# Multi-head attention layers: the small stages share the score banks, and the weighted sum goes ahead of the half unit of the maxima

## The edit

The small stages ("riders") leave the third bank of M. They are written in blocks of 128 columns behind the 384 score columns of the banks S (two blocks with scores 0, the third with scores 1), and ScalarE takes them out behind the two exponentials. What needs further arithmetic goes through a ring of three buffers (`stage`) to GpSimd, which now does the normalising product, the residual addition and the values' bias; VectorE keeps the maxima, the reciprocal and the layer-norm statistics. The scores of the step behind a rider wait until all of it has been taken. Every step now has one whole and one half, in the order: whole, rider and scores 0, rider and scores 1, weighted sum, half. The items of the first round run over four banks, taken by ScalarE. The single-head layers are not touched.

```diff
+    assert 2 * NU == 3 * T
     FINISH_STEP = 11
+    PRE_STEPS = T + T - 1 - FINISH_STEP
+    PRE_ROWS = T + 3
+    def half_of(i):
+        return 3 * (i // 2) + 1, i % 2
+    def whole_of(i):
+        return 3 * (i // 2) + 2 * (i % 2)
+    DEN_STEP, WIDEN_STEP, Y_STEP, TR_STEP = 2, 5, 8, 14
+    ITEM_STEPS = (6, 10, 16)
...
-    def small_at(n, kt):
+    def rider(n, kt):
         if kt == DEN_STEP and n:
             return "den", n - 1
         if kt == WIDEN_STEP and n:
             return "wide", n - 1
         if kt == Y_STEP and n and n % GROUPS == 0:
             return "y", n - 1
+        if kt == TR_STEP and n + 1 < N:
+            return "rows", n + 1
         if item_at(n, kt):
             return "item", item_at(n, kt)
-        return None
...
-        return None
-    PRE_STEPS, AHEAD = 24, 1
-    PRE = [[("A", take("A")), ("B", take("B"))] for _ in range(PRE_STEPS)]
-    WORK = {}
-    for n in range(N):
-        for kt in range(T):
-            small = small_at(n, kt)
-            target = NU * (n + 1) + NU * (kt + T - FINISH_STEP) / T
-            row = [("A", take("A"))]
-            if small:
-                row.append(small)
-                if N * NU - len(todo) < target + AHEAD:
-                    row += [("A", take("A")), ("B", take("B"))]
-            elif kt == TR_STEP and n + 1 < N:
-                row += [("rows", n + 1), ("B", take("B"))]
-            else:
...
+            def normalise(m):
+                user = "wide", m
+                pool.wait_ge(*left(user))
+                nc.gpsimd.tensor_tensor(o_norm[:, m % GROUPS, :], o_sb[:], stage[:, STAGE_NO[user] % STAGES, :],
+                                        ALU.mult).then_inc(stage_used, 1)
+            def residual(m):
+                user = "y", m
+                r, qc, _ = place(m)
+                b = r % NB
+                x_chunk = X[:, b * T + qc * QT:b * T + (qc + 1) * QT, :].rearrange("p t c -> p (t c)")
+                pool.wait_ge(*left(user))
+                nc.gpsimd.tensor_tensor(x_chunk, stage[:, STAGE_NO[user] % STAGES, :], x_chunk, ALU.add).then_inc(x_updated, 1)
...
             def part(r, kind, c):
-                n = kq_no(r, kind, c)
+                n, user = kq_no(r, kind, c), ("item", (r, kind, c))
                 parts = (k_part if kind == "K" else q_part)[:, :, c * QC:(c + 1) * QC]
-                pool.wait_ge(item_out, item_no((r, kind, c)) + 1)
+                of = stage[:, STAGE_NO[user] % STAGES, :]
...
+            def values(r, c):
+                layer, user = r // NB, ("item", (r, "V", c))
+                pool.wait_ge(*left(user))
+                for t in range(QT):
+                    ins_ = nc.gpsimd.tensor_tensor(
+                        v[:, r % 2, c * QT + t, :, 0:DH],
+                        stage[:, STAGE_NO[user] % STAGES, t * C:(t + 1) * C].rearrange("p (h d) -> p h d", h=HEADS),
+                        bv[:, layer, :].rearrange("p (h d) -> p h d", h=HEADS), ALU.add)
+                ins_.then_inc(stage_used, 1)
...
+            def take_narrow(kind, m):
+                if kind == "rows":
+                    if m:
+                        act.wait_ge(rows_placed, m * 16 * NPART * 2)
+                    nc.scalar.copy(neg_rows[:], S[0:NPART * COMBOS, 0, RIDE:RIDE + P]).then_inc(rider_left, 1)
+                if kind == "den":
+                    if m:
+                        act.wait_ge(inv_ready, m)
+                    nc.scalar.copy(den_sb[:], S[:, 0, RIDE:RIDE + COMBOS]).then_inc(rider_left, 1)
...
+            def take(user, ride, of):
+                kind, what = user
+                if is_staged(user):
+                    out = stage[:, STAGE_NO[user] % STAGES, ride]
+                    if STAGE_NO[user] >= STAGES:
+                        act.wait_ge(stage_used, STAGE_NO[user] - STAGES + 1)
+                if kind == "item" and what[1] == "X":
+                    r, _, c = what
+                    out = xT[:, c * QC + ride.start:c * QC + ride.stop]
+                if kind == "item" and what[1] in "KQ":
+                    layer, which = what[0] // NB, "QK".index(what[1])
+                    ins_ = nc.scalar.activation(out, of, ACT.Identity, bias=head_bias[:, layer, which:which + 1],
+                                                scale=head_scale[:, layer, which:which + 1])
+                elif kind == "item" and what[1] == "X" and NORMED[what[0] // NB]:
+                    layer = what[0] // NB
+                    ins_ = nc.scalar.activation(out, of, ACT.Identity, bias=cols[:, layer, 3:4], scale=cols[:, layer, 2:3])
+                else:
+                    ins_ = nc.scalar.copy(out, of)
+                ins_.then_inc(rider_left, 1)
...
+            def take_part(user, part):
+                if user[0] in ("den", "rows"):
+                    if part == 0:
+                        take_narrow(*user)
+                elif part == 0:
+                    take(user, slice(0, 2 * P), S[:, 0:2, RIDE:RIDE + P])
+                else:
+                    take(user, slice(2 * P, 3 * P), S[:, 2, RIDE:RIDE + P])
+            act.wait_ge(scales_set, 1)
+            for i, item in enumerate(ITEMS):
+                act.wait_ge(item_ready, i + 1)
...
+            act.wait_ge(rows_ready, 1)
+            take_narrow("rows", 0)
             for n in range(N):
                 for kt in range(T):
-                    exp_tile(n, kt, 0)
-                    if kt == TR_STEP and n + 1 < N:
-                        copy_rows(n + 1)
-                    exp_tile(n, kt, 1)
+                    for hp in range(2):
+                        exp_tile(n, kt, hp)
+                        if rider(n, kt):
+                            take_part(rider(n, kt), hp)
                     if kt == 0 and n:
                         copy_out(n - 1)
...
             def invert(n):
-                dve.wait_ge(den_ready, n + 1)
-                nc.vector.reciprocal(den_inv[:], Z[:, 0:COMBOS]).then_inc(inv_ready, 1)
-            def normalise(n):
-                dve.wait_ge(wide_ready, n + 1)
-                nc.vector.tensor_tensor(o_norm[:, n % GROUPS, :], o_sb[:], Z[:, 0:QC], ALU.mult).then_inc(norm_done, 1)
-            def residual(n):
-                r, qc, _ = place(n)
-                b = r % NB
-                dve.wait_ge(y_ready, (n + 1) // GROUPS)
-                x_chunk = X[:, b * T + qc * QT:b * T + (qc + 1) * QT, :]
...
-            def take_item(r, kind, c):
-                layer = r // NB
-                dve.wait_ge(item_ready, item_no((r, kind, c)) + 1)
-                if kind == "X":
-                    out = xT[:, c * QC:(c + 1) * QC]
-                    if NORMED[layer]:
-                        ins_ = nc.vector.tensor_scalar(out, Z[:, 0:QC], cols[:, layer, 2:3], cols[:, layer, 3:4], ALU.mult, ALU.add)
-                    else:
-                        ins_ = nc.vector.tensor_copy(out, Z[:, 0:QC])
-                if kind in "KQ":
-                    n, which = kq_no(r, kind, c), "QK".index(kind)
-                    if n >= WHOLES:
-                        dve.wait_ge(low, n - WHOLES + 1)
-                    ins_ = nc.vector.tensor_scalar(unsplit[:, n % WHOLES, :], Z[:, 0:QC], head_scale[:, layer, which:which + 1],
-                                                   head_bias[:, layer, which:which + 1], ALU.mult, ALU.add)
-                if kind == "V":
-                    for t in range(QT):
-                        ins_ = nc.vector.tensor_tensor(v[:, r % 2, c * QT + t, :, 0:DH],
-                                                       Z[:, t * C:(t + 1) * C].rearrange("p (h d) -> p h d", h=HEADS),
-                                                       bv[:, layer, :].rearrange("p (h d) -> p h d", h=HEADS), ALU.add)
...
                 rooted = r + 1 < ROUNDS and NORMED[(r + 1) // NB]
                 for kt in range(T):
-                    for i, (kind, what) in enumerate(WORK[n, kt]):
-                        piece(kind, what)
-                        if i == 0 and kt == FINISH_STEP + 1 and n + 1 < N:
-                            max_finish(n + 1)
-                    if not WORK[n, kt] and kt == FINISH_STEP + 1 and n + 1 < N:
+                    s = PRE_STEPS + n * T + kt
+                    if s < N * T:
+                        max_whole(s)
+                    if kt == FINISH_STEP + 1 and n + 1 < N:
                         max_finish(n + 1)
+                    if kt == DEN_STEP + 1 and n:
+                        invert(n - 1)
+                    if s < N * T:
+                        max_half(s)
                     if rooted and k == STATS_GROUP:
                         row_stats(r + 1, kt)
...
-            def max_half(u, e):
+            def max_half(n):
+                u, e = half_of(n)
                 stacks_in(u)
-                pe.wait_ge(*bank2_free(("B", (u, e))))
+                if n:
+                    pe.wait_ge(b_done, n)
                 for mm in products(2, u, e):
                     pass
```

(229 more changed lines are left out.)

77 lines of the change are left out of this document (21 added, 56 removed).

## What the kernel has to compute

```python
xf = x.reshape(B, L, C)                       # L = 2304, C = 128
q, k, v = split(xf @ Wqkv + bqkv)             # 8 heads of 16
scores = einsum('bqhd,bkhd->bhqk', q, k) / sqrt(16)
out = einsum('bhqk,bkhd->bqhd', softmax(scores), v).reshape(B, L, C) @ Wo + bo
x = x + out                                   # layer 2: q, k, v from layernorm(x)
```

## Baseline

| what | value |
|---|---|
| time, median of 3 runs | 5186.5 us (5186.45 to 5187.72) |
| the profiled execution: its time, its span | 5187.36 us, 5185.6 us |
| PE busy over the span | 4921.5 us (95%) |
| DVE busy | 4089.4 us (79%) |
| ACT busy | 3334.6 us (64%) |
| POOL busy | 531.1 us (10%) |
| 1000 to 2000 us (multi-head): PE, DVE, ACT busy | 965.04, 923.14, 763.32 us |
| granted clock there | 1.00 |
| 4000 to 5185 us (single-head): PE, DVE, ACT busy | 1149.93, 643.79, 500.15 us |

### Profiler output for the unedited kernel

The page is one execution under the profiler, slowest core; times in us unless marked ns, Lnnn a source line. Parts: engine busy times, 40 slices in busy tenths (PEclk is TensorE's granted clock), DMA queues, the critical chain, the costliest instruction groups (busy, mean ns, idle before and its releaser), DMA issues. The chain is left out here.

```text
span 5185.6 us, 90841 instructions
## 1 busy us (share of the span) xinstructions
PE 4921.5 (95%) x36096; PEld 1985.6 (38%) x36096; DVE 4089.4 (79%) x5804; ACT 3334.6 (64%) x4562; POOL 531.1 (10%) x970
## 2 busy tenths in 40 slices
PE   4999999999999999999999999999699999999998
PEld 1223233322322323232332233222366666666665
DVE  4999998999999999999999999997355555555554
ACT  0777877777777777777777777878344444444443
POOL 3010001001001101100110110000110111011000
PEclk9999999999999999999999999999899999999999
DMA  3001000100100100010010001000000000000001
GB/s 69 1 1 29 2 1 15 15 1 8 22 1 1 22 8 1 12 18 2 1 24 6 2 15 15 1 2 1 7 1 1 1 1 1 1 1 1 1 1 37
DMA packets 49164, 45.64 MB, mean 9 GB/s; under 512 B 13410, under 2 KB 43364, under 8 KB 48740
## 3 DMA queue, kind: packets, MB, share of 16 engines
q1 hardware_dynamic: 48740, 39.83, 4.5%
HBM read 6.17 MB, written 4.72 MB: 2 GB/s over the span
## 5 line engine op out<-in xcount | busy, mean ns | idle before, releaser
L460 ACT ACTIVATE probs<-S 128x768 f32<-128x768 f32 x3456 | 2668.1, 810 | 818.1 <-PE S L702 798.8
L497 DVE TENSOR_REDUCE max_part<-M 128x2 f32<-128x1024 f32 (+1 forms) x1862 | 2266.1, 1217 | 198.0 <-PE M L665 194.5
L712 PE MATMUL O<-probs,v 128*32 128x384 f32 x13824 | 1475.4, 499 | 0.6 <-ACT probs L460 0.5
L665 PE MATMUL M<-ks,qs 48*128 48x512 f16 (+1 forms) x5760 | 1279.4, 366 | 107.7 <-DVE max_part L497 72.9
L507 DVE TENSOR_REDUCE max_part<-M 128x1 f32<-128x512 f32 (+1 forms) x1460 | 993.8, 681 | 51.7 <-PE M L665 51.7
L702 PE MATMUL S<-qs,ks 50*128 50x384 f16 x6912 | 988.6, 327 | 2.6 <-ACT probs L460 2.3
L665 PEld LDWEIGHTS M<-ks,qs 48*128 48x128 f16 x5760 | 320.6, 93 | 1472.8 <-DVE max_part L497 942.0
L1119 DVE TENSOR_REDUCE mxp<-S 128x2 f32<-128x1024 f32 (+1 forms) x432 | 400.4, 955 | 442.8 <-PE S L1281 432.5
L1300 PE MATMUL O<-prT,va 128*128 128x384 f32 x1728 | 685.7, 487 | 0.0
L1073 ACT COPY prT<-Tb 128x384 f32<-128x384 f32 x432 | 206.6, 478 | 603.4 <-PE Tb L1289 603.4
L702 PEld LDWEIGHTS S<-qs,ks 50*128 50x128 f16 x6912 | 347.0, 94 | 376.7 <-ACT probs L460 269.7
(11 more groups left out here) (130 smaller groups left out, 2039.8 us busy)
## 6 DMA issues: line engine op xcount, KB each, us to landing
ks<-k_part SPq DMA_DIRECT2D x192, 72.0 KB, 2.6
qs<-q_part SPq DMA_DIRECT2D x192, 72.0 KB, 2.7
qs<-neg_rows SPq DMA_DIRECT2D x384, 1.5 KB
out_dram<-X SPq DMA_DIRECT2D x4, 1152.0 KB, 10.2
wqkv<-in_L_conv_Wqkv_dram SPq DMA_DIRECT2D x1, 192.0 KB
wqkv<-in_L_conv_w_qkv_dram SPq DMA_DIRECT2D x1, 192.0 KB
wo<-in_L_conv_Wo_dram SPq DMA_DIRECT2D x8, 8.0 KB
wo<-in_L_conv_w_out_dram SPq DMA_DIRECT2D x8, 8.0 KB
```

Of the source, the lines that this page charges most:

```text
L460: nc.scalar.activation(probs[:, kt % 2, 2 * hp:2 * hp + 2, :], S[:, 2 * hp:2 * hp + 2, 0:QC], ACT.Exp, scale=UNLIFT).then_inc(exp_done, 1)
L497: nc.vector.tensor_reduce(out, of, axis=AX.X, op=ALU.max).then_inc(a_done, 1)
L665: yield nc.tensor.matmul(M[:, bank, w * keys:(w + 1) * keys], qs[rows, r % 2, g, qc, pair, t * P:(t + 1) * P], ks[rows, r % 2, 2 * g + pai ...
L712: mm = nc.tensor.matmul(O[j * HCOL:(j + 1) * HCOL, 0:QC], v[:, r % 2, kt, g * HG + j, :], probs[:, kt % 2, j, :], start=(kt == 0), stop=(k ...
```

## Expected

A two-step ring through TensorE and VectorE was to set multi-head steps at 1.83 us against 1.74, +155 us; less 40, 30, 40 and 20 us, about +20 us: 5205 us, range 5090 to 5290.

## Timing with the edit

The edit cost 4.9% of the run time.

| | us |
|---|---|
| before, median of 4 | 5186.5 (5186.45 to 5187.72) |
| changed, median of 4 | 5439.1 (5437.8 to 5440.3) |
| ratio, 95% interval | 1.0486 (1.0468 to 1.0505) |

The kernel is 253 us slower. All of it lies in the multi-head stage: the first single-head score product moves from 3703.9 to 3954.0 us. The first multi-head scores start earlier (135.9 us before, 119.1 after, by the score lines of the two traces), so the 96 groups took 267 us more. The clock is no part of it: TensorE's granted clock is 1.00 between 1000 and 2000 us in both traces.

What follows compares the result with a forecast made beforehand.

Steps and rivals of the forecast that it cites:

- the ring: Multi-head steps: the half's matmul behind the weighted sum closes a two-step loop, 3.67 us, 1.83 a step against 1.74: +155 us.
- three-block riders: Steps where ScalarE takes a three-block small stage in two copies: 2.2 us of ScalarE plus 0.4, no gain over the old step.
- Small VectorE operations hidden in the ring's slack: Multi-head stage: small VectorE operations would no longer cost time, fitting into slack of the two-step loop: -40 us.
- Denominators -30 us: The denominators' step of each multi-head group was expected to shrink by 0.3 us, -30 us in total.
- rows -40 us: The step with the rows product in each multi-head group was expected to shrink by 0.4 us, -40 us in total.
- The first round's pipelined items: First round of the multi-head stage: its items, now pipelined, were expected to save 20 us.
- The other side: Strongest way to a faster kernel: the half arrives in time, steps stay at 1.74 us, near 5080 us; faster had 0.38.
- four small gains: Terms set against the +155 us: rows -40, denominators -30, small VectorE operations -40, first round's pipelined items -20.

## Looking back

### Why the prediction was right in direction and wrong in size

The prediction was 5205 us, range 5090 to 5290, with slower at one half. The kernel took 5439.1 us, 149 us above the range: +19 us was forecast, +253 measured. The direction held, and so did the ring that the prediction named as the cost. What failed is the rest of the sum: three-block riders were put at no cost at all, and most of the gains set against the ring did not come.

**The main cause is the order in TensorE's queue.** In a step, the matmul of the maxima's half unit was moved behind the weighted sum. It then reaches VectorE so late that the next whole unit's reduce waits for the half's reduce, and the whole's matmul after that waits for its bank: a ring over two steps. With only this order put back in the changed kernel it took 5260.1 us, 179 us less. In steps that hold nothing else, two steps took 3.46 us before, 3.74 changed and 3.44 with the order put back. VectorE's wait in front of the half's reduce is the sign of it: 51.7 us before, 557.0 us after, 164.0 us with the order put back. With half of the half's columns left out of the reduce, 0.265 us less, and TensorE's queue as it was, those two steps took 3.49 us and the changed kernel 147 us less: the ring does pass through VectorE. With only this order changed in the kernel before, it took 5397.6 us instead of 5188.8, 209 us more; there two ordinary steps took the same 3.74 us, but about 120 us came in another way, by small stages whose product waited for the half's bank.

**The second cause is the riders' chain** (a rider is a small stage written behind the scores), 71 us net: ScalarE does exponential, copy, exponential, copy in one strict row, and the next step's scores wait for the last copy. A late wait at the scores also holds up everything behind them: the Trainium skill, "TensorE: Matmul & The Clock Gate", section "Step-by-step: what each phase is for", states that matmuls stay in program order and only weight loads are pulled ahead. The trace agrees: the weighted sum starts at 1657.22 us, 0.43 us behind the scores that had waited 0.66 us, though what it needs was ready. Letting scores 0 wait only for the first copy won just 44 us, since scores 1 behind them wait all the same. With that and with shorter copies, on top of the old order, the kernel took 5163.7 us.

Step by step:

- *The ring, +155 us (3.67 us for two steps, 1.83 a step).* The right mechanism, mis-sized. In the changed kernel it measures 3.73 to 3.83 us: the half follows the whole by 1.43 us and not 1.35, because about 0.09 us pass where TensorE turns from the scores to the weighted sum. In the kernel before, the interval from half to weighted sum (0.31 us) had held it. At 0.28 us for two steps the ring would cost 242 us if it set every step; the order cost 179.
- *Small VectorE operations hidden in the ring's slack, -40 us.* Mostly not there: about 13 us. The layer-norm operations lengthened their groups by 16.6 us in all before and by 14.6 after. They are issued between the half's and the next whole's reduce, which is on the ring: that leg is 0.69 us with one and 0.61 without (half's reduce 1616.71, whole's 1617.32). The finishing of the maxima, issued in front of the half's reduce, was hidden: its two steps lost 0.12 us before and nothing after, 11 us in 96 groups. With this term the prediction had the order at 155 - 40 = 115 us; it is 179.
- *Three-block riders cost what they had cost, 0 us.* The largest error. Steps 4 to 11, 16 and 17 of a group took 21.07 us before and 23.60 after. With the old order put back they still took 22.32, that is 1.25 us more a group, 120 us in 96 groups. ScalarE's part was taken as 2.2 us by plain copies. K, Q and normed X are scaled and biased from per-partition operands and take 0.56 + 0.47 us where copies take 0.37 + 0.28; plain copies in their place won 33 us. The Trainium skill, "ScalarE: Activation LUTs", section "What ACT_TABLE_LOAD costs", gives about 93 ns for each such operand. The trace agrees: 559 - 366 = 193 ns for the two. How the rest of the 120 us splits was not measured. The 71 us are net of what the rows' steps, the first round and the other stretches gained with the old order (25, 17 and about 8 us).
- *Denominators -30 us, rows -40 us.* The denominators' two steps went from 4.41 to 4.50 us, no gain: their matmuls stand in front of scores 0 and start the exponential late (1.13 us idle at 1663.56 us; 0.14 us in most such steps before). The rows' two steps went from 4.13 to 4.07; with the old order they reach 3.87, that is 0.26 x 96 = 25 us, so the ring took this gain too.
- *The first round's pipelined items, -20 us.* Right: the first scores start 17 us earlier.
- *The other side, near 5080 us if the half arrives in time.* This does not follow from the terms: without the ring, gains of 90 to 130 us give 5057 to 5097 us. With the half in time the kernel took 5260.1 us, so the cost of the riders alone ruled it out.

The range failed because the riders' term was put at nothing, and because a known cost (the ring) was paid back by four small gains of 130 us, of which about 36 came (17 + 13 + 6).

What stays open: the split of the 71 us between late exponentials (rider matmuls ahead of the scores) and the late copies was not run by itself. That the order costs 179 us and not the ring's full 242, because rider steps hold some slack for it, is argued, not shown.

### What to carry to other kernels

Where two single-buffered tiles alternate between two engines, add up the ring over both of them, two steps long, before moving anything in front of either producer; an engine 83% busy (VectorE between 1000 and 2000 us of the changed kernel) can still be the limit through such a ring, and work taken off it wins time only where it lies on the ring (0.265 us off the half's reduce won 147 us; 89 us less VectorE work elsewhere did not keep the kernel from slowing). A gain that lies on the same ring or behind the same in-order wait as the cost is no offset to it. And when work is moved to an engine with time to spare, count its length between the two operations that others wait for, in the very form it will have (here scaled from per-partition operands, not a plain copy).

### What was not expected of the hardware

ScalarE's read of 128 columns each from two banks took 366 ns and of 128 columns from one bank 284 ns as plain copies; scaled and biased by per-partition columns 559 and 468 ns. The same 384-column product of a normalised output took VectorE 0.54 us from the bank and GpSimd 1.00 us from the staging buffer; no run measured what this costs the kernel. The half's reduce took 690 ns for 512 columns and 425 ns for 256, so halving it saves 38% of it.
